# Feed-forward steps placed later in a state-space row, and fewer throwaway transposes

## The edit

Two edits. The table of places gives each place later or fewer steps, so that from "c3" on every place holds the steps that its forerunner two steps ahead had; the number of steps is the same. In front of the step sizes of the next row, 8 transposes are issued instead of 24.

```diff
-        FILL = {"c1": (0, 1), "c2": (2, 3), "c3": (4, 5), "tm": (6, 7), 0: (8, 9), 1: (10, 11), 2: (12, 13),
-                3: (14, 15), "norm": (16, 17, 18), "back": (19,), "out": (20,), "norm2": (21,), "end": (22,)}
+        FILL = {"c1": (0,), "c2": (1,), "c3": (2, 3), "tm": (4, 5), 0: (6, 7), 1: (8, 9), 2: (10, 11), 3: (12, 13),
+                "norm": (14, 15, 16), "back": (17, 18), "out": (19,), "norm2": (20,), "end": (21, 22)}
 
         def ffn_act(act, r, p):
 
@@ -2460,7 +2460,7 @@
                         turn(hx, bank_f, g_filled)
                     fill("norm")
                     if not last:
-                        throwaway(bank_small, 24)
+                        throwaway(bank_small, 8)
                         steps(b + 1)
                     pe.wait_ge(hn_ready, 2 * b + 1)
                     turn(hn, bank_t, t_filled)
```

## The computation

```python
h = _rmsnorm(hidden_states, ln1_w)
z, xv, Bv, Cv, dt = jnp.split(h @ W_in, splits, axis=-1)
xBC = silu(causal_conv4([xv, Bv, Cv]) + conv_b)
dt = softplus(dt + dt_bias)
y = _ssd(xh * dt, dt * a, Bh, Ch, 128) + D * xh       # chunks of 128 tokens
h = res + _rmsnorm(y * silu(z), norm_w) @ W_out
out = h + silu(rms(h) @ w1) * (rms(h) @ w3) @ w2      # the feed-forward, 1024 wide
```

## Where the time went without the edit

| | before |
|---|---|
| median of 3 runs | 998.56 us (997.11 to 998.94) |
| the profiled execution, its time | 990.87 us |
| its span | 989.1 us |
| TensorE busy in the span | 861.8 us (87%) |
| VectorE busy | 626.6 us (63%) |
| ScalarE busy | 444.5 us (45%) |
| mean granted TensorE clock | 0.931 |
| TensorE busy from 594 to 622 us, in row 1's chunks | 27.34 of 28.00 us |
| TensorE busy from 640 to 658 us, at row 2's beginning | 14.32 of 18.00 us |

### One profiled run, no edit

One profiled execution on the slowest core, in us unless ns is written; L12 is line 12 of the kernel. 1 busy time (PEld: TensorE's weight loads), 2 busy tenths in 40 slices (PEclk: granted clock), 3 DMA queues, 4 the chain that ended last, 5 costly groups with the idle time before them and its releaser, 6 DMA issues. The chain is left out here.

```text
span 989.1 us, 17498 instructions
## 1 busy us (share of the span) xinstructions
PE 861.8 (87%) x6544; PEld 699.3 (71%) x6544; DVE 626.6 (63%) x1532; ACT 444.5 (45%) x971; POOL 242.6 (25%) x319
## 2 busy tenths in 40 slices
PE   6688988989999889999675979979979798899994
PEld 5444444544545579999664879979979697799994
DVE  4768968877777455455588657657666464464555
ACT  2446766656787453333241442452443232443331
POOL 3013812841884123222110100100100100142220
PEclk9769999999999999999976979999989799899998
DMA  9700730760486091383170000000000002923815
GB/s 266 249 1 1 295 113 1 291 250 2 161 333 269 4 355 45 126 312 123 47 303 0 1 1 2 1 0 0 0 1 1 1 1 82 412 93 124 303 40 181
DMA packets 46493, 118.49 MB, mean 120 GB/s; under 512 B 5892, under 2 KB 28572, under 8 KB 42064
## 3 DMA queue, kind: packets, MB, share of 16 engines
q1 hardware_dynamic: 43344, 109.44, 30.7%
q0 software_dynamic: 3072, 8.03, 2.2%
HBM read 69.96 MB, written 47.87 MB: 119 GB/s over the span
## 5 line engine op out<-in xcount | busy, mean ns | idle before, releaser
L719 DVE TENSOR_REDUCE attn_nm<-banks 128x2 f32<-128x1024 f32 x128 | 154.2, 1218 | 35.6 <-PE banks L918 35.1
L575 ACT ACTIVATE attn_pt<-banks 128x512 f32<-128x512 f32 x256 | 139.4, 597 | 31.2 <-PE banks L940 28.3
L940 PE MATMUL banks<-attn_qp,attn_kp 64*128 64x512 f32 x256 | 104.8, 477 | 5.9 <-ACT attn_pt L575 4.8
L918 PE MATMUL banks<-attn_kp,attn_qp 64*128 64x512 f32 x256 | 92.1, 482 | 8.8 <-DVE attn_nm L719 5.8
L1235 ACT ACTIVATE moe_sil<-banks 128x256 f32<-128x256 f32 (+1 forms) x96 | 36.7, 382 | 130.6 <-PE banks L67 130.0
L65 PE MATMUL banks<-ssm_ft_hi,ssm_w_hi 128*128 128x256 f32 x256 | 79.0, 308 | 15.8 <-DVE ssm_work L1921 15.6
L955 PE MATMUL banks<-attn_pt,attn_v 128*32 128x256 f32 x1024 | 82.9, 399 | 6.8 <-ACT attn_ot L564 6.8
L1245 DVE TENSOR_TENSOR moe_hid<-moe_sil,banks 128x256 f32<-128x256 f32 (+1 forms) x96 | 40.2, 419 | 67.2 <-ACT moe_sil L1235 66.9
L940 PEld LDWEIGHTS banks<-attn_qp,attn_kp 64*128 64x128 f32 x256 | 43.6, 192 | 47.3 <-ACT attn_pt L575 25.4
L2011 POOL TENSOR_TENSOR ssm_rq<-ssm_ms,proj_nhalf 128x4 f32<-128x4 f32 x8 | 11.7, 1459 | 261.7 <-DVE ssm_ms L2308 261.7
L66 PE MATMUL banks<-ssm_ft_lo,ssm_w_hi 128*128 128x256 f32 x256 | 75.7, 296 | 0.0
(11 more groups left out here) (352 smaller groups left out, 2556.8 us busy)
## 6 DMA issues: line engine op xcount, KB each, us to landing
moe_expert_hi<-split_experts SPq DMA_DIRECT2D x14, 704.0 KB, 6.5
moe_expert_lo<-split_experts SPq DMA_DIRECT2D x14, 704.0 KB, 7.6
attn_raw<-in_wexp SPq DMA_DIRECT2D x18, 544.0 KB, 4.6
split_experts<-split_first_hi SPq DMA_DIRECT2D x5, 1088.0 KB, 6.7
split_experts<-split_first_lo SPq DMA_DIRECT2D x5, 1088.0 KB, 8.9
moe_expert_hi<-split_experts SPq DMA_DIRECT2D x14, 384.0 KB, 8.3
moe_expert_lo<-split_experts SPq DMA_DIRECT2D x14, 384.0 KB, 9.2
split_experts<-split_second_hi SPq DMA_DIRECT2D x4, 1088.0 KB, 6.7
```

The costliest lines, as they stand in the source:

```text
L575: act.activation(pt[:, T % 3, a, :], ps_sc[:, a % 2, :], ACT.Exp, scale=HD ** -0.5).then_inc(exp_done, 1)
L719: dve.tensor_reduce(nm[:, qt, 2 * i:2 * i + 2], ps_ring[:, ring.slot(name), :, :], AX_X, ALU.max, negate=True).then_inc(emptied["dve"], 1)
L918: ins = pe.matmul(o[:, half, :], qp[rows, i, at:at + P], kp[rows, i // 2, :], start=True, stop=True)
L940: pe.matmul(ps_sc[:, a % 2, :], kp[rows, g, P * kt:P * (kt + 1)], qp[rows, 2 * g + a // 2, :], start=True, stop=True).then_inc(sc_filled, 1)
```

## Timing with the edit

Change in run time: +0.58%.

The change made the kernel slower. The median rose from 996.08 us (991.91 to 998.94, 15 runs) to 1002.21 us (995.24 to 1003.60, 15 runs), a ratio of 1.0058 with a 95% interval of 1.0042 to 1.0074. Timed once more on another occasion it took 1000.29 us against 993.51 us, 1.0087 (1.0052 to 1.0122). The forecast was 996.0 us with a range up to 1001.0. It started from the 998.56 us of three runs, so it meant 2.5 us faster; measured are 6.1 us slower. Of the 15 executions of the change, 14 took 1000.05 to 1003.60 us at a mean granted clock of 0.921 to 0.928, and one took 995.24 us at 0.933.

The account below looks back on a forecast made before the run. TensorE was taken to set the pace in the loop over rows. Rows 1 and 2 near zero, row 0 0.6 us, last row about 0.9 and clock 1 us made 2.5 us faster: 996.0 us, range 991.5 to 1001.0.

Parts of the forecast that it names:

- At the row's beginning: VectorE runs both convolutions back to back; TensorE waits about 2.2 us ahead of the transposes, 4.6 ahead of the third step.
- The 0.66 us wait of the last chunk: In chunk three, TensorE's wait of 0.66 us was to go away.
- The step sizes 1.9 us later: In "norm", ScalarE's copies of the turned row wait for the last silu; step sizes start near 701.3 instead of 699.44.
- the dropped transposes: In "norm", the 16 dropped transposes (24 take 2.78 us) were mostly to turn into a wait.
- The clock: One unbroken TensorE stretch behind the single wait should let the clock recover sooner, put at 1 us.
- longer waits: In "c2" and "norm", they might hold the clock at 0.50 for 3 us more in three rows: 1001 us.
- The row's end: One unit more, 1.4 us, stands at the row's end ahead of the running sums.
- Row 0 and the last row: Row 0 was to win 0.6 us by fewer transposes, the last row about 0.9 us.

## Review

### Why the prediction was wrong

**The main cause.** The kernel got 0.58% slower because TensorE's granted clock falls to 0.50 as the step sizes of the next row (24 small matmuls) begin, and stays there for some 10 us, in the two rows of the loop. In front of the step sizes TensorE waits 1.7 us for VectorE's low halves of the turned row, and 8 transposes leave this wait unfilled. With the new table and 16 transposes instead of 8 (0.84 us of wait left) the clock falls 3.7 us after the step sizes' first matmul instead of 0.5, and is low for about 3 us. That kernel took 993.59 us against 993.83 us of the kernel before. The stretch from the turn of the scanned row, which leads into "norm", to the 30 transposes ahead of the row's second norm took 23.8 us in it instead of 27.1. Twice 3.25 us in those rows and some 1.2 us in row 0 (56.2 to 56.5 us with 8 transposes, 55.1 to 55.2 us with 16 or 24) make 7.7 us, against 6.6 to 7.4 us by the ratios of the change to the new table with 24 and with 16 transposes.

**At the row's beginning, right.** The forecast was that VectorE would run its two convolutions back to back and TensorE wait once, 4.6 us instead of 3.09 and 1.31, with 2.2 us ahead of the transposes. Measured: 4.42 to 4.81 us and 1.90 to 2.13 us. The gain to the first chunk was put at 2.7 us per row and came to 3.2, 0.4 and 2.2 us. Before the change the clock was low there for about 10, 3 and 10 us, after it for about 7 us each time, and the row that had only 3 us gained least.

**The 0.66 us wait of the last chunk, wrong.** It was said to go away. It went along with the last up-step, step 15, from 7.4 us ahead of the step sizes (692.07 against 699.44) to 4.3 us ahead of them (702.34 against 706.63).

**The step sizes 1.9 us later, right in the place, wrong in the price.** They start 7.42 us after the turn instead of 5.39, 2.0 us later, and the dropped transposes did turn into a wait, of 1.7 us. In the forecast's sum that wait has no price: dropping 16 transposes was to cost nothing in rows 1 and 2. This is the step that failed. With 24 transposes in it the same table costs 2 us there and no more; with 8 it costs 5.2 us.

**The clock, wrong on the whole.** One unbroken busy stretch behind a single wait was to give back 1 us. At the rows' beginnings the traces go that way: the clock was low there for about 20 us in all with the change, in both executions, against 24 us before and 27 us with the old table and 8 transposes. Two of the five other traces of the new table have 24 us too, so the gain is small and not sure. At "norm" it cost 3.25 us in each of two rows, and that decided it. The forecast named longer waits, "norm" among them, as the way to end slower, 3 us more at 0.50 in each of three rows and 1001 us. The place and the kind were those. The size came close in part by luck: at "norm" the clock was low for some 7 us more, in two rows. The forecast gave a slower kernel a chance of 0.23.

**The row's end, right.** One unit more ahead of the running sums was put at 1.4 us; the way from the last turn to the sums went from 2.29 to 3.70 us. The new table is behind the old one by two steps only up to "norm"; at "out" and "norm2" it is behind by one, and "end" holds the two steps 21 and 22.

**Row 0 and the last row.** Row 0 was to win 0.6 us by fewer transposes. It lost 2.4 us against the trace of before and 1.3 us against the three traces with 16 or 24 transposes there. The clock went low for about 7 us from 2 us after the step sizes' first matmul; in those three it went low for 3 us from 3.7 to 3.9 us after it. The last row was to win 0.9 us and won 0.3 up to its last turn.

**What the table is worth.** With all 24 transposes the new table alone took 994.53 us against 993.95 us, 0.9992 (0.9964 to 1.0020). The gain at the rows' beginnings and the losses at "norm" and at the row's end cancel, as the forecast's sum had it for rows 1 and 2.

**What stays open.** Why the old table bears an even longer wait is not shown. There a wait of 2.06 us ahead of the step sizes left them at full clock, and the kernel took 995.21 us against 993.95 (1.0018). Two accounts fit. One is that it takes two waits close together, 0.66 us ahead of the last up-step and 1.7 us ahead of the step sizes: with 16 transposes ahead of the last up-steps, which take the first wait away, the second did no harm (996.40 us against 993.51, 1.0023). Against it stands one trace: with 16 transposes behind the step sizes both waits were there in both rows, and the clock fell 2.5 and 3.7 us after the step sizes' first matmul, while the kernel took 1006.35 us. The other is the moment of the wait. Counted from the end of the row's first low stretch, the step sizes began at 33.7 to 33.8 us in the four rows where the clock fell at once, and at 33.9 to 35.1 us in the six rows where a wait of 1.7 to 2.1 us did not bring the fall forward, with one wait or two. No run moved the waits without changing them, so this is a fit and not a proof. The one execution of the change at 995.24 us, of which there is no trace, suggests that the early fall does not come every time.

The Trainium skill describes the pattern on the page "TensorE: Matmul & The Clock Gate", section "HAM oscillation — how this bites in real kernels": waits between TensorE's bursts make the gate throttle again, so that each burst starts slowly. The traces of the change agree in kind: the step sizes took 4.74 us, where they took 2.70 us with the wait filled. There the waits are for DMA and of about 3 to 5 us; here they are for VectorE's low halves, and 1.7 us was enough in four rows, while 1.7 to 2.1 us was not in six.

### What to carry to other kernels

Transposes that nobody reads can be worth more than their time, where they keep TensorE's clock from falling early: 0.9 us of them per row, wholly inside a wait, were worth about 7 us in this kernel. When steps are moved between the gaps of another chain, look where the small waits that belong to them land, and whether one comes to stand beside another. If throwaway work is to be cut, first take away the wait that it stands in: with ScalarE and VectorE splitting the turned row into halves ahead of two steps of the feed-forward, so that TensorE found the low halves ready, 8 transposes did as well as 24 (993.07 us against 993.83 us).

### What the runs showed of the hardware

The loss is not in proportion to the wait. With the new table a wait of 0.84 us cost as little as none (23.8 us from the turn of the scanned row to the transposes ahead of the second norm) and one of 1.71 us cost 3.25 us more, but not each time: with 16 transposes behind the step sizes the same wait left them at full clock. How long the clock stayed low went with where it fell. When it fell 0.3 to 0.5 us after the step sizes' first matmul it was low for about 10 us (4 rows), at 1.8 to 2.3 us for about 7 us (7 rows), and from 2.4 us on for about 3 us (15 rows); in one row it did not fall. That the one sets the other is not shown. The granted clock of single stretches also followed the emptiness with a delay that differed: with the old table and 8 transposes TensorE was busy 0.94 of 3 us at a clock of 1.00, and the low part began 2.7 us after the wait's end. And the length of the low part can differ at the same work: at the rows' beginnings of the kernel before, the clock was low from about 657 to 661 us in row 2 and from 732 to 743 us in row 3, each time around or behind a wait of 3.1 to 3.5 us.
